# A two-layer decoder in one launch: attention loads issued a group earlier, bf16 q and k stored by the projection, combine in quarters

## The chip, the cores and the metric

The kernel runs on one core of one Trainium2 chip. The metric is the device time of the whole launch in microseconds.

## The reference, cut to what matters

The decoder has six blocks, each added to `x` (2 x 1024 tokens of 256 features, float32): causal self-attention with rotary positions, cross-attention to 77 context rows, a mixture of experts with one expert for each token, wide self-attention (16 heads of 64), cross-attention again, and a block of non-causal self-attention (16 heads of 16) with a mixture of experts that takes two experts for each token.

```
x = x + L0_attn(layernorm(x))            # causal, head size 16
x = x + L0_xattn(layernorm(x), ctx)
x = x + L0_ffn(layernorm(x))             # 1 of 8 experts
x = x + L1_attn(layernorm(x))            # head size 64
x = x + L1_xattn(layernorm(x), ctx)
x = x + L1_ffn(layernorm(x))             # attention, head size 16, then 2 of 8 experts
# each attention: softmax(q k^T * scale) v
# each expert block: out[token] = sum over its experts of weight * expert(token)
```

## The kernel before

The blocks run as stages, one after the other, with a barrier of all engines between two of them. Each stage has its own SBUF tiles and semaphores, and stages hand data on through scratch tensors in DRAM. A narrow attention stage (`a0` causal, `a5` not) works on 8 groups of 4 heads and one batch element; q and k come as three bf16 parts each, in 24 transfers for a group, with one more for the values; TensorE first makes scores by rows, from which VectorE takes each query's maximum, then scores by columns with the maximum subtracted, which ScalarE exponentiates, then the product with the values. The row scores of group g+1 run inside the body of group g, about from its middle on. SyncE issues all loads of group g+1, moves the maxima into the q tile, and exchanges the sums of group g-1 through DRAM, in the order of its program; there are three sets of buffers. The wide attention stage (`a3`) has 16 groups of two heads in two sets of buffers, loads q and k in float32, and ScalarE makes the bf16 copies that the row scores use; `t3` is the projection in front of it. The combine stages fetch each token's expert results by one indirect transfer of GpSimd for each 128 tokens and expert, and VectorE begins when all are there.

Of the kernel before, what the change touches and what calls it, by code (L numbers as in the profile page):

```python
# [25 lines left out]
ALU = mybir.AluOpType  # L26
# [149 lines left out]
def token_stage(nc, G, tag, *, norm, attn=None, resid=None, units=(), rope=False, wide=None,  # L176
                wf=None, bf=None, fscale=None, wv=None, bv=None, heads_group=4, hd=16, outs=None, gate=None,
# [26 lines left out]
    with Stage(nc, tag) as st:  # L204
# [25 lines left out]
        if NS:  # L230
            fo = [st.sb(f"f{p}", [P, USET, C]) for p in range(2)]
        if NS and wide is None:
            rr = [st.sb(f"r{p}", [P, USET, C]) for p in range(2)]
            parts = [st.sb(f"parts{p}", [P, USET, 3, C], BF16) for p in range(2)]
# [97 lines left out]
        with st.block() as block:  # L332
# [33 lines left out]
            @block.gpsimd  # L366
            def _(pool):
                if outs is None and not NS or wide is not None:
# [82 lines left out]
            def _(act):  # L451
                def step(front, back):
# [6 lines left out]
                    if back:  # L459
# [3 lines left out]
                        for s in range(NS):  # L463
# [11 lines left out]
                            else:  # L475

                                if wide is not None:
                                    wait(act, f_out[b], uses * store_per_use)
                                else:
                                    wait(act, parts_ready, c - 1)  # L480
# [23 lines left out]
            def _(dve):  # L504
# [26 lines left out]
                def step(front, middle, back):  # L531
# [700 lines left out]
def narrow_attention_stage(nc, G, tag, *, q, k, v, o, sums, causal=False):  # L1232
# [78 lines left out]
    with Stage(nc, tag) as st:  # L1311
# [17 lines left out]
        ld = [st.sem(f"loaded{p}") for p in range(3)]  # L1329
# [23 lines left out]

        n_ld = len(list(loads(0, 0)))

        with st.block() as block:
            @block.sync
            def _(sp):
                def load(g):

                    p = g % 3
                    wait(sp, pv_done, (g - 2) * NUG)
                    for n, (dst, src) in enumerate(loads(p, g)):
                        if n == (n_ld - 1) // 3 * 2 and g < 3:
                            sp.wait_ge(ones_set[min(p, 1)], 1)
                        sp.dma_start(dst, src).then_inc(ld[p], 16)
# [11 lines left out]
                def exchange(g):  # L1378

                    p = g % 3  # L1380
                    sp.wait_ge(o_copied, 2 * (g + 1))
                    sp.dma_start(sums[0, p % 2].rearrange("(h t) -> h t", h=H), osb[p][hd:P:32, :]).then_inc(sums_out, 16)
                    sp.wait_ge(sums_out, 16 * (g + 1))
                    sp.dma_start(sm[:], sums[0, p % 2].rearrange("(p x) -> p x", p=P)).then_inc(sums_in, 16)
                    sp.wait_ge(rec_done, g + 1)
                    sp.dma_start(sums[1, p % 2].rearrange("(p x) -> p x", p=P), inv[:]).then_inc(inv_out, 16)
                    sp.wait_ge(inv_out, 16 * (g + 1))

                    wait(sp, o_done, g)
                    for h in range(H):  # L1390
                        sp.dma_start(rec[32 * h:32 * h + hd, :],
                                     sums[1, p % 2, h * S:(h + 1) * S].partition_broadcast(hd)).then_inc(inv_in, 16)

                load(0)
# [12 lines left out]
                exchange(NG - 1)  # L1407

            @block.gpsimd
            def _(pool):  # L1410
                for p in (1, 2):
                    for e in range(2):
                        pool.memset(ks[p][64 * e + 32:64 * e + 64, 0], 1.0)
                    pool.drain()
                pool.memset(rec[:], 0.0)
                pool.drain()
                pool.sem_inc(ones_set[1], 1)
                for g in range(NG):
                    p = g % 3

# [14 lines left out]
            def _(pe):  # L1435
# [40 lines left out]
                def run(slot):  # L1476
# [8 lines left out]
                    if pos == 0:  # L1485
                        pe.wait_ge(ld[owner % 3], 16 * n_ld * (owner // 3 + 1))
# [6 lines left out]
                def cols_pair(g, n):  # L1493
# [3 lines left out]
                    p, at = g % 3, g * NPER + n  # L1497
                    if n in (0, UNIT0):
# [63 lines left out]
            def _(act):  # L1562
# [7 lines left out]

                for g in range(NG):
# [90 lines left out]
def wide_attention_stage(nc, G, tag, *, q, k, v, o, sums):  # L1662
# [11 lines left out]
    with Stage(nc, tag) as st:  # L1674
# [20 lines left out]
        ld = [st.sem(f"loaded{p}") for p in range(2)]  # L1695
        vld = [st.sem(f"values_loaded{p}") for p in range(2)]
        mld = [[st.sem(f"max_placed{p}{w}") for w in range(2)] for p in range(2)]
        set_up, cast_done = st.sem("constants_set"), st.sem("cast")
# [9 lines left out]
        with st.block() as block:  # L1708
            @block.sync
            def _(sp):  # L1710

                def load_qk(front):
                    g, p, r = front
                    feats, cols = bass.ds(r * P, P), slice(p * S, (p + 1) * S)

                    wait(sp, st_ready, (g - 1) * 2 * QT)
                    sp.dma_start(kf[p][:], k[feats, cols]).then_inc(ld[p], 16)
                    sp.dma_start(qf[p][:], q[feats, cols]).then_inc(ld[p], 16)

# [41 lines left out]
                def step(front, back):  # L1761
                    if not back:
                        sp.wait_ge(set_up, 1)
                        load_qk(front)
                        load_v(front)
                        place(front, 0)
# [4 lines left out]
                    for w in range(2):  # L1771
                        u = 2 * g + w
                        if w == 0 and front:
                            load_qk(front)
                        if later:
                            store(u - 2, w, *before)
                        if w == 0 and front:
                            load_v(front)
                        if later or w:
                            sums_to_rows(u - 1, 1 - w)  # L1780
                        if w == 0:
                            place(back, 1)
                        elif front:
                            place(front, 0)
# [10 lines left out]
                two_halves_late(sp, n_groups, step)  # L1795
# [4 lines left out]
            def _(pool):  # L1800
# [19 lines left out]
                two_halves_late(pool, n_groups, step)  # L1820

            @block.tensor
            def _(pe):
                pe.wait_ge(set_up, 1)

                def rows_step(piece, w, j):
# [4 lines left out]
                    if w == 0 and j == 0:  # L1831
                        pe.wait_ge(cast_done, 2 * (g + 1))
# [13 lines left out]
                def cols_unit(back, w, i):  # L1846
# [4 lines left out]
                    if i == 0:  # L1851

# [90 lines left out]
                two_halves_late(pe, n_groups, step)  # L1943

            @block.scalar
            def _(act):
# [14 lines left out]
                def cast(piece, which):  # L1961

                    g, p, r = piece
                    dst, src = ((qs, qf), (ks, kf))[which]
                    act.wait_ge(ld[p], 16 * 2 * (r + 1))
                    act.activation(dst[p][:], src[p][:], ACT.Copy).then_inc(cast_done, 1)

                def step(front, back):
                    if not back:
                        for which in range(2):  # L1970
                            cast(front, which)
# [3 lines left out]
                    for w in range(2):  # L1975
                        u = 2 * g + w
                        for i in range(QT):
# [8 lines left out]
                            if w == 0 and front and i in (1, 2):  # L1986
                                cast(front, i - 1)
# [6 lines left out]
                two_halves_late(act, n_groups, step)  # L1994

            @block.vector
            def _(dve):
# [78 lines left out]
                two_halves_late(dve, n_groups, step)  # L2076
# [316 lines left out]
def combine_stage(nc, G, tag, K, results, place, weight, add, out=None):  # L2393

    with Stage(nc, tag) as st:
        got = st.sb("got", [P, K * NT, D])
        fetched, ready, stored = st.sem("fetched"), st.sem("ready"), st.sem("stored")
        X = G["X"]
        with st.block() as block:  # L2399
            @block.gpsimd  # L2400
            def _(pool):
                for t in range(NT):
                    for k in range(K):
# [3 lines left out]
                        ).then_inc(fetched, 16)  # L2407

            @block.vector
            def _(dve):  # L2410
                dve.tensor_tensor(X[:], X[:], add[:], ALU.add)
                dve.drain()
                dve.wait_ge(fetched, 16 * K * NT)
                for k in range(K):
                    for t in range(NT):
                        ins = dve.scalar_tensor_tensor(X[:, t, :], got[:, t * K + k, :], weight[:, k, t:t + 1],  # L2416
                                                       X[:, t, :], ALU.mult, ALU.add)
                        if k == K - 1:
                            ins.then_inc(ready, 1)
                    dve.drain()  # L2420
# [12 lines left out]
def decoder(nc, A, out):  # L2433
# [5 lines left out]
    QKW = nc.dram_tensor("qk_wide_scratch", (2048, T), F32, kind="Internal").ap()  # L2439
    VW = nc.dram_tensor("vw_scratch", (HEADS // 2, P, NT, 2 * 65), F32, kind="Internal").ap()  # L2440
# [16 lines left out]
    with Stage(nc, "g") as g:  # L2457
# [27 lines left out]
        token_stage(nc, G, "t3", norm="ln", resid=G["X"], units=[{}] * 16, wide=QKW, wf=A["wf3"],  # L2485
                    bf=A["bf3"], wv=A["wv3"], bv=A["bv3"], outs=VW, heads_group=2, hd=64)
        wide_attention_stage(nc, G, "a3", q=QKW[0:1024], k=QKW[1024:2048], v=VW, o=OW, sums=SW)
# [76 lines left out]
```

## Time and profile before

| what | value |
|---|---|
| median of 3 runs | 3373.61 us (3369.86 to 3378.38) |
| the profiled execution | 3373.81 us, its span 3372.2 us |
| PE / DVE / ACT / POOL busy | 74% / 47% / 34% / 24% of the span |
| DMA | 305.92 MB, mean 91 GB/s |
| first narrow stage, first load issued | at 162.80 us |
| first narrow stage, first matmul | at 179.65 us |
| token stage before it, last projection matmul | at 139.82 us, 1.89 us long |

Read the busy shares as averages over stages with different limits: TensorE is nearly always at work in the wide attention and the experts, and far less in the causal narrow attention. A wait in the profile is the idle time of one engine just before an instruction, put down to what ended it. A DMA wait named by the tile `a_vs` is the wait for the last transfer of a whole group, because the values are loaded last and all 25 transfers count on one semaphore.

### The profile page before, as it was taken

What the parts mean: (1) busy time and instruction counts of PE and PEld (TensorE: products, weight loads), DVE (VectorE), ACT (ScalarE), POOL (GpSimd) and SP (SyncE); (2) the same over time, 40 slices, a digit from 0 to 9 for tenths busy, and PEclk for the clock granted to TensorE, in tenths of its full rate; (3) what the DMA queues carried; (4) which work ended last, traced back from release to release, by engine and by line L of the source; (5) the groups of instructions that cost most, each with busy time, mean ns of one, the idle gap of its engine ahead of it and who ended that gap; (6) DMA issues with size and microseconds to landing.
All of it is one profiled execution on the core that took longest, in us unless ns stands there. A gap on an engine that the chain in (4) does not pass through costs nothing. (4 is left out here: it accounts for less than half of the span.)

```text
span 3372.2 us, 47408 instructions
## 1 busy us (share of the span) xinstructions
PE 2488.9 (74%) x16056; PEld 1354.3 (40%) x16056; DVE 1584.1 (47%) x2600; ACT 1132.9 (34%) x2025; POOL 808.9 (24%) x646
## 2 busy tenths in 40 slices
PE   4566766485399499599999998856649999509992
PEld 3422322334288466232322332724512222308881
DVE  3765542645233311455555553433858886322222
ACT  1234434141000033244444444123127777201110
POOL 1501011300100200166666666110510111030004
PEclk7868778766699799799999999957869999759996
DMA  3453231441466345222222211453443332145653
GB/s 110 93 60 51 40 58 39 77 80 40 147 202 203 125 141 144 69 62 61 64 64 63 64 58 38 142 84 75 94 59 52 46 50 37 39 156 167 195 184 96
DMA packets 279690, 305.92 MB, mean 91 GB/s; under 512 B 70158, under 2 KB 233908, under 8 KB 279028
## 3 DMA queue, kind: packets, MB, share of 16 engines
q1 hardware_dynamic: 260852, 259.63, 30.8%
q0 software_dynamic: 18688, 44.33, 5.5%
q8 instruction: 90, 1.47, 0.2%
q14 instruction: 60, 0.49, 0.1%
HBM read 206.55 MB, written 96.50 MB: 90 GB/s over the span
## 5 line engine op out<-in xcount | busy, mean ns | idle before, releaser
L1605 DVE TENSOR_REDUCE a_mxw<-a_rows 128x2 f32<-128x1024 f32 (+1 forms) x448 | 481.3, 1106 | 219.8 <-PE a_rows L1454 131.3
L1580 ACT ACTIVATE a_probs<-a_cols 128x512 f32<-128x512 f32 (+3 forms) x896 | 445.7, 550 | 353.5 <-PE a_cols L1454 180.9
L2007 DVE TENSOR_REDUCE a_mxw<-a_rows 128x2 f32<-128x1024 f32 x256 | 313.5, 1225 | 263.0 <-PE a_rows L1836 260.9
L1983 ACT ACTIVATE a_probs<-a_cols 128x1024 f32<-128x1024 f32 x256 | 261.6, 1023 | 257.8 <-PE a_cols L1863 247.9
L1817 POOL TENSOR_TENSOR a_sums<-a_sums,a_probs 128x1024 f32<-128x1024 f32 x128 | 305.4, 2386 | 162.0 <-ACT a_probs L1983 148.9
L1466 PE MATMUL a_rows<-a_ks,a_qs 48*128 48x512 bf16 (+3 forms) x896 | 177.1, 395 | 186.7 <-DMA a_vs<-v_scratch 167.5
L1506 PE MATMUL a_cols<-a_qs,a_ks 50*128 50x512 bf16 (+7 forms) x1792 | 288.1, 378 | 20.8 <-DMA a_qs<-a_nparts 10.7
L2316 PE MATMUL e_psU<-e_xT,e_w 128*128 128x256 f32 x1280 | 287.7, 383 | 20.2 <-DMA e_w<-in_w 10.5
L1859 PE MATMUL a_cols<-a_qf,a_kf 64*128 64x512 f32 x1024 | 272.6, 611 | 18.1 <-ACT a_probs L1983 18.1
L2316 PEld LDWEIGHTS e_psU<-e_xT,e_w 128*128 128x128 f32 x1280 | 244.1, 192 | 59.8 <-issue 26.5
L426 PE MATMUL t_psP<-t_xT,t_wf 128*128 128x256 f32 x1024 | 238.6, 390 | 35.6 <-ACT t_xT L493 13.0
L1534 PE MATMUL a_out<-a_probs,a_vs 128*17 128x256 f32 (+4 forms) x3328 | 263.0, 390 | 0.2 <-ACT a_probs L1580 0.2
L1877 PE MATMUL a_out<-a_probs,a_vs 128*64 128x512 f32 x1024 | 251.1, 612 | 0.0
L426 PEld LDWEIGHTS t_psP<-t_xT,t_wf 128*128 128x128 f32 x1024 | 196.7, 195 | 71.7 <-ACT t_xT L493 9.4
L1817 POOL TENSOR_TENSOR a_sums<-a_probs 128x1024 f32<-128x1024 f32 x64 | 150.2, 2347 | 312.3 <-ACT a_probs L1983 312.3
L403 PE MATMUL t_psY<-t_wo,t_attnT 128*128 128x256 f32 x512 | 143.7, 442 | 103.7 <-DMA t_attnT<-attn_scratch 79.1
L1424 POOL TENSOR_TENSOR a_on<-a_osb,a_rec 128x1024 f32<-128x1024 f32 x16 | 37.6, 2352 | 751.8 <-DMA a_rec<-sums_scratch 751.8
L2329 PE MATMUL e_psD<-e_w,e_h 128*128 128x256 f32 x896 | 206.2, 379 | 0.0
L1466 PEld LDWEIGHTS a_rows<-a_ks,a_qs 48*128 48x128 bf16 x896 | 44.2, 96 | 359.3 <-DMA a_vs<-v_scratch 134.7
L2404 POOL DMA_INDIRECT m_got<-results_scratch,g_place x48 | 53.6, 1116 | 556.1 <-PEq L2399 542.1
L2329 PEld LDWEIGHTS e_psD<-e_w,e_h 128*128 128x128 f32 x896 | 167.3, 190 | 21.2
L403 PEld LDWEIGHTS t_psY<-t_wo,t_attnT 128*128 128x128 f32 x512 | 112.6, 227 | 124.6 <-issue 106.1
(220 smaller groups left out, 2870.4 us busy)
## 6 DMA issues: line engine op xcount, KB each, us to landing
e_w<-in_w SPq DMA_DIRECT2D x72, 512.0 KB
e_w<-in_w SPq DMA_DIRECT2D x32, 1024.0 KB
qk_wide_scratch<-t_f SPq DMA_DIRECT2D x32, 512.0 KB, 2.9
q_scratch<-t_parts POOLq DMA_DIRECT2D x128, 96.0 KB, 2.4
a_qs<-q_scratch SPq DMA_DIRECT2D x192, 64.0 KB
a_ks<-k_scratch SPq DMA_DIRECT2D x192, 64.0 KB
a_qs<-q_scratch SPq DMA_DIRECT2D x96, 128.0 KB
sorted_scratch<-r_zero SPq DMA_DIRECT2D x40, 256.0 KB
```

The costliest lines, as they stand in the source:

```text
L403: mm = pe.matmul(psY[p][:, t, :], ot[p][:, k, t * P:(t + 1) * P], wo[:, k, :], start=(k == 0), stop=(k == kf - 1))
L426: mm = pe.matmul(psP[slot][:, 0:C], wfs[:, k, m * P:(m + 1) * P], xT[p][:, k, :], start=(k == 0), stop=(k == KD - 1))
L1506: return pe.matmul(dst[e][:, 0:512 - c0], ks[p][rows, kind, i // 4, hp, i % 4 * P:(i % 4 + 1) * P], qs[p][rows, kind, w, hp, c0:512], star ...
L1534: mm = pe.matmul(psO[32 * h:32 * h + VC, a:b], vs[p][:, i, h, :], pr[ug % RING][:, h, a:b], start=i == 0, stop=ug + 1 == unit_end[w] and p ...
L1580: act.activation(pr[ug % RING][:, 2 * hp + e, c0:512], psC[(2 * at + e) % 3][:, 0:512 - c0], ACT.Exp, scale=scale).then_inc(ex_done, 1)
L1605: dve.tensor_reduce(mxw[w][:, a, :, hp, t % 4:t % 4 + 1], src[:, :, 0:n], AX.X, ALU.max).then_inc(s_free, 1)
L1817: pool.tensor_tensor(acc[:], acc[:] if n else pr[i - 1][:], pr[i][:], ALU.add).then_inc(added, 1)
L1859: pe.matmul(dst[:, h, :], kf[p][rows, i * P:(i + 1) * P], qf[p][rows, queries], start=True, stop=False)
L1983: act.activation(pr[i][:], psC[i % 2][:], ACT.Exp, scale=scale).then_inc(ex_done, 1)
L2007: dve.tensor_reduce(mxw[:, j % 2, :, j // 2:j // 2 + 1], psR[:], AX.X, ALU.max).then_inc(s_free, 1)
L2316: mm = pe.matmul(psU[n % 4][:, 0:R], ws[p][:, k, m * P:(m + 1) * P], xT[p][:, k, :], start=(k == 0), stop=(k == KD - 1))
L2329: mm = pe.matmul(psD[p][:, t, :], h[p][:, m, t * P:(t + 1) * P], w2s[p][:, m, :], start=(m == 0), stop=(m == NF - 1))
```

## The change

1. Narrow attention: the loads of group g+2, instead of g+1, are issued during group g. They are split into a main part (needed by the row scores) and a rest, with a semaphore each. For group 0 SyncE and ScalarE issue half each; GpSimd issues those of group 1. The exchange of the sums moves from SyncE to GpSimd.
2. Wide attention: the projection stage also makes bf16 copies of q and k on VectorE, and GpSimd stores them; the attention stage loads them two groups ahead, and ScalarE's copies are gone. The waits ahead of the other loads are gone too, since the order on SyncE's queue implies them, and one more round at each end is peeled off the loop.
3. Combine: the gathers count on four semaphores, one for each quarter of the tokens, and VectorE adds a quarter when it is there.

```diff
+def two_halves_peeled(eng, n, step):
+
+    step((0, 0, 0), None)
+    for g in range(3):
+        step((g + 1, (g + 1) % 2, (g + 1) // 2), (g, g % 2, g // 2))
+    with eng.Fori(0, n // 2 - 3) as i:
+        step((2 * i + 4, 0, i + 2), (2 * i + 3, 1, i + 1))
+        step((2 * i + 5, 1, i + 2), (2 * i + 4, 0, i + 2))
+    for g in range(n - 3, n - 1):
+        step((g + 1, (g + 1) % 2, (g + 1) // 2), (g, g % 2, g // 2))
+    step(None, (n - 1, 1, n // 2 - 1))
+
...
+                if wide is not None:
+                    def step(front, back):
+                        if not back:
+                            return
+                        c, p, r = back
+                        for s in range(NS):
+                            b, uses = set_buffer(back, s)
+                            pool.wait_ge(fb_cast, c * NS + s + 1)
+                            dst = wide_b[SETS[s][0] * P:(SETS[s][-1] + 1) * P, bass.ds(c * C, C)]
+                            pool.dma_start(dst.rearrange("(i p) t -> p i t", p=P), fb[b][:]).then_inc(fb_out[b], 16)
+
+                    two_halves(pool, NC, step)
+                    for b in range(2):
+                        pool.wait_ge(fb_out[b], NC * NS // 2 * 16)
                     return
...
+                        for s in range(NS if wide is not None else 0):
+                            b, uses = set_buffer(middle, s)
+                            dve.wait_ge(act_free, c * n_units + SETS[s][-1] + 1)
+
+                            wait(dve, fb_out[b], uses * 16)
+                            dve.tensor_copy(fb[b][:], fo[b][:]).then_inc(fb_cast, 1)
...
-        def loads(p, g):
-
-            for s in range(len(MAIN_PARTS)):
+        def scores_loads(g, kind, which):
+
+            p = g % 3
+            x, t = ((q, qs), (k, ks))[which]
+            for s, parts in enumerate((MAIN_PARTS, REST_PARTS)[kind]):
                 for e in range(2):
                     rows = slice(64 * e + 16 * s, 64 * e + 16 * s + 16)
-                    for kind, parts in enumerate((MAIN_PARTS, REST_PARTS)):
-                        for x, t, part in ((q, qs, parts[s][0]), (k, ks, parts[s][1])):
-                            src = x.rearrange("i g o f t -> i (g o) f t")[part, 2 * g:2 * g + 2]
-                            yield (t[p][rows, kind].rearrange("r a m t -> r (a m) t"),
-                                   src.rearrange("a (m e r) t -> e r (a m) t", e=2, r=16)[e])
-            yield (vs[p][:].rearrange("p (a t) h x -> p a (t h x)", a=2),
-                   v.rearrange("g o p t x -> (g o) p (t x)")[2 * g:2 * g + 2].rearrange("a p x -> p a x"))
-
-        n_ld = len(list(loads(0, 0)))
+                    src = x.rearrange("i g o f t -> i (g o) f t")[parts[which], 2 * g:2 * g + 2]
+                    yield (t[p][rows, kind].rearrange("r a m t -> r (a m) t"),
+                           src.rearrange("a (m e r) t -> e r (a m) t", e=2, r=16)[e])
+
+        def values_load(g):
+
+            return (vs[g % 3][:].rearrange("p (a t) h x -> p a (t h x)", a=2),
+                    v.rearrange("g o p t x -> (g o) p (t x)")[2 * g:2 * g + 2].rearrange("a p x -> p a x"))
+
+        n_main = 2 * 2 * len(MAIN_PARTS)
+        n_rest = n_main + 1
+
+        def load_main(eng, g, which):
+            for dst, src in scores_loads(g, 0, which):
+                eng.dma_start(dst, src).then_inc(main_ld[3 if g == 1 else g % 3], 16)
+
+        def load_rest(eng, g, which):
+            for dst, src in scores_loads(g, 1, which):
+                eng.dma_start(dst, src).then_inc(rest_ld[3 if g == 1 else g % 3], 16)
+            if which == 0:
+                eng.dma_start(*values_load(g)).then_inc(rest_ld[3 if g == 1 else g % 3], 16)
+
+        def loaded(sems, g, n):
+
+            return (sems[3], 16 * n) if g == 1 else (sems[g % 3], 16 * n * (g // 3 + (g % 3 != 1)))
 
         with st.block() as block:
             @block.sync
             def _(sp):
                 def load(g):
 
-                    p = g % 3
+                    if g == 2:
+                        sp.wait_ge(ones_set[1], 1)
                     wait(sp, pv_done, (g - 2) * NUG)
-                    for n, (dst, src) in enumerate(loads(p, g)):
-                        if n == (n_ld - 1) // 3 * 2 and g < 3:
-                            sp.wait_ge(ones_set[min(p, 1)], 1)
-                        sp.dma_start(dst, src).then_inc(ld[p], 16)
+                    for which in range(2):
+                        load_main(sp, g, which)
+                    for which in range(2):
+                        load_rest(sp, g, which)
 
...
+                load_main(sp, 0, 0)
+                load_rest(sp, 0, 0)
                 place(0, 0)
                 for g in range(NG):
-                    if g + 1 < NG:
-                        load(g + 1)
                     if causal:
                         place(g, 1)
-                    if g:
-                        exchange(g - 1)
+                    if g + 2 < NG:
+                        load(g + 2)
                     if not causal:
                         place(g, 1)
                     if g + 1 < NG:
                         place(g + 1, 0)
-                exchange(NG - 1)
 
             @block.gpsimd
             def _(pool):
@@ -1412,11 +1453,33 @@
                     for e in range(2):
                         pool.memset(ks[p][64 * e + 32:64 * e + 64, 0], 1.0)
                     pool.drain()
+                pool.sem_inc(ones_set[1], 1)
+                for which in range(2):
+                    load_main(pool, 1, which)
+                for which in range(2):
+                    load_rest(pool, 1, which)
                 pool.memset(rec[:], 0.0)
                 pool.drain()
-                pool.sem_inc(ones_set[1], 1)
+
+                def exchange(g):
+
+                    p = g % 3
+                    pool.wait_ge(o_copied, 2 * (g + 1))
+                    pool.dma_start(sums[0, p % 2].rearrange("(h t) -> h t", h=H), osb[p][hd:P:32, :]).then_inc(sums_out, 16)
+                    pool.wait_ge(sums_out, 16 * (g + 1))
+                    pool.dma_start(sm[:], sums[0, p % 2].rearrange("(p x) -> p x", p=P)).then_inc(sums_in, 16)
+                    pool.wait_ge(rec_done, g + 1)
+                    pool.dma_start(sums[1, p % 2].rearrange("(p x) -> p x", p=P), inv[:]).then_inc(inv_out, 16)
+                    pool.wait_ge(inv_out, 16 * (g + 1))
+
+                    wait(pool, o_done, g)
+                    for h in range(H):
+                        pool.dma_start(rec[32 * h:32 * h + hd, :],
+                                     sums[1, p % 2, h * S:(h + 1) * S].partition_broadcast(hd)).then_inc(inv_in, 16)
+
                 for g in range(NG):
                     p = g % 3
+                    exchange(g)
...
+                        pe.wait_ge(*loaded(rest_ld, g, n_rest))
...
+                act.wait_ge(ones_set[0], 1)
+                load_main(act, 0, 1)
+                load_rest(act, 0, 1)
...
                 def load_qk(front):
                     g, p, r = front
                     feats, cols = bass.ds(r * P, P), slice(p * S, (p + 1) * S)
-
-                    wait(sp, st_ready, (g - 1) * 2 * QT)
                     sp.dma_start(kf[p][:], k[feats, cols]).then_inc(ld[p], 16)
                     sp.dma_start(qf[p][:], q[feats, cols]).then_inc(ld[p], 16)
 
+                def load_rows(front):
+
+                    g, p, r = front
+                    feats, cols = bass.ds(r * P, P), slice(p * S, (p + 1) * S)
+                    sp.dma_start(qs[p][:], qb[feats, cols]).then_inc(rld[p], 16)
+                    sp.dma_start(ks[p][:], kb[feats, cols]).then_inc(rld[p], 16)
+
                 def load_v(front):
                     g, p, r = front
-                    wait(sp, pv_done, (g - 1) * 2 * QT)
                     sp.dma_start(vs[p][:].rearrange("p t x -> p (t x)"),
                                  v[bass.ds(r, 1), :, p * QT:(p + 1) * QT, :].rearrange("g p t x -> p (g t x)")
                                  ).then_inc(vld[p], 16)
@@ -1760,9 +1833,11 @@
 
                 def step(front, back):
                     if not back:
-                        sp.wait_ge(set_up, 1)
+                        load_rows(front)
                         load_qk(front)
                         load_v(front)
+                        load_rows((1, 1, 0))
+                        sp.wait_ge(set_up, 1)
                         place(front, 0)
                         return
                     g, p, r = back
@@ -1770,17 +1845,19 @@
                     before = (1 - p, r if p else r - 1)
                     for w in range(2):
                         u = 2 * g + w
+                        if later:
+                            store(u - 2, w, *before)
+                        if later or w:
+                            sums_to_rows(u - 1, 1 - w)
+
                         if w == 0 and front:
                             load_qk(front)
-                        if later:
-                            store(u - 2, w, *before)
-                        if w == 0 and front:
                             load_v(front)
-                        if later or w:
-                            sums_to_rows(u - 1, 1 - w)
                         if w == 0:
                             place(back, 1)
                         elif front:
+                            if not isinstance(g, int) or g + 2 < n_groups:
+                                load_rows((g + 2, p, r + 1))
                             place(front, 0)
                         if later or w:
                             sums_from_rows(u - 1, 1 - w)
@@ -1792,7 +1869,7 @@
                         spread_inverses(u, 1)
                         store(u, 1, p, r)
 
-                two_halves_late(sp, n_groups, step)
+                two_halves_peeled(sp, n_groups, step)
...
-                def cast(piece, which):
-
-                    g, p, r = piece
-                    dst, src = ((qs, qf), (ks, kf))[which]
-                    act.wait_ge(ld[p], 16 * 2 * (r + 1))
-                    act.activation(dst[p][:], src[p][:], ACT.Copy).then_inc(cast_done, 1)
-
                 def step(front, back):
                     if not back:
-                        for which in range(2):
-                            cast(front, which)
                         return
...
-                            if w == 0 and front and i in (1, 2):
-                                cast(front, i - 1)
...
-        fetched, ready, stored = st.sem("fetched"), st.sem("ready"), st.sem("stored")
+        fetched = [st.sem(f"fetched{q}") for q in range(4)]
+        ready, stored = st.sem("ready"), st.sem("stored")
         X = G["X"]
         with st.block() as block:
             @block.gpsimd
@@ -2404,20 +2474,21 @@
                         pool.indirect_dma_start(
                             got[:, t * K + k, :], None, results,
                             bass.IndirectOffsetOnAxis(ap=place[:, k * NT + t:k * NT + t + 1], axis=0)
-                        ).then_inc(fetched, 16)
+                        ).then_inc(fetched[t // QUARTER], 16)
 
             @block.vector
             def _(dve):
                 dve.tensor_tensor(X[:], X[:], add[:], ALU.add)
                 dve.drain()
-                dve.wait_ge(fetched, 16 * K * NT)
-                for k in range(K):
-                    for t in range(NT):
-                        ins = dve.scalar_tensor_tensor(X[:, t, :], got[:, t * K + k, :], weight[:, k, t:t + 1],
-                                                       X[:, t, :], ALU.mult, ALU.add)
-                        if k == K - 1:
-                            ins.then_inc(ready, 1)
-                    dve.drain()
+                for q in range(4):
+                    dve.wait_ge(fetched[q], 16 * K * QUARTER)
+                    for k in range(K):
+                        for t in range(q * QUARTER, (q + 1) * QUARTER):
+                            ins = dve.scalar_tensor_tensor(X[:, t, :], got[:, t * K + k, :], weight[:, k, t:t + 1],
+                                                           X[:, t, :], ALU.mult, ALU.add)
+                            if k == K - 1:
+                                ins.then_inc(ready, 1)
+                        dve.drain()
```

## Rows read from the trace of the kernel before

**Rows 1.** Waits by engine, whole span, then 170 to 960 us: total us, times, longest.

```profile
PE a_rows L1466 <- DMA a_vs<-v_scratch: 167.5, 15, 37.9
ACT a_qs L1966 <- DMA a_qf<-qk_wide_scratch: 83.5, 15, 23.0
...
PE a_rows L1466 <- DMA a_vs<-v_scratch: 119.4, 8, 37.9
```

**Rows 2.** Busy us by stretch (us, PE, PEld, DVE, ACT, POOL, PEclk, DMA, GB/s).

```profile
250.00:350.00 100.00, 65.70 (x951) 28.91 (x943) 48.55 (x64) 45.52 (x105) 8.84 (x10) 0.83 0.35 50
...
1720.00:2080.00 360.00, 338.55 (x1750) 109.92 (x1752) 206.47 (x227) 169.69 (x185) 241.13 (x103) 0.98 0.19 57
```

**Rows 3.** Chain that ended last, its end (start us, us, what).

```profile
3352.05 2.55 DMA m_got<-results_scratch,g_place
3354.89 2.07 DVE g_X L2416 x5
...
3363.86 3.96 DVE g_X L2416 x10
```

More of the change, by code:

```diff
@@ L231, in token_stage @@
             fo = [st.sb(f"f{p}", [P, USET, C]) for p in range(2)]
+        if wide_b is not None:
+            fb = [st.sb(f"fb{p}", [P, USET, C], BF16) for p in range(2)]
+            fb_out = [st.sem(f"fb_stored{p}") for p in range(2)]
+            fb_cast = st.sem("fb_cast")
         if NS and wide is None:
@@ L367, in _ @@
             def _(pool):
-                if outs is None and not NS or wide is not None:
+                if outs is None and not NS:
+                    return
+                if wide is not None:
+                    def step(front, back):
+                        if not back:
+                            return
+                        c, p, r = back
[7 more added lines that the diff above has]
+                        pool.wait_ge(fb_out[b], NC * NS // 2 * 16)
                     return
@@ L478, in step @@
                                     wait(act, f_out[b], uses * store_per_use)
+                                    wait(act, fb_cast, c * NS + s - 1)
                                 else:
@@ L1328, in narrow_attention_stage @@
             masks_set = st.sem("masks_set")
-        ld = [st.sem(f"loaded{p}") for p in range(3)]
+        main_ld = [st.sem(f"main_loaded{p}") for p in range(4)]
+        rest_ld = [st.sem(f"rest_loaded{p}") for p in range(4)]
         mld = [[st.sem(f"max_placed{p}{w}") for w in range(2)] for p in range(3)]
@@ L1376, in place @@
                                          nparts[w][TR // 2 * e:TR // 2 * (e + 1), i, :]).then_inc(mld[p][w], 16)
[L1378 to L1394, printed above, removed]
+                load_main(sp, 0, 0)
+                load_rest(sp, 0, 0)
                 place(0, 0)
                 for g in range(NG):
-                    if g + 1 < NG:
-                        load(g + 1)
                     if causal:
                         place(g, 1)
-                    if g:
-                        exchange(g - 1)
+                    if g + 2 < NG:
+                        load(g + 2)
                     if not causal:
@@ L1497, in cols_pair @@
                     p, at = g % 3, g * NPER + n
+                    if n == 0:
+                        pe.wait_ge(*loaded(rest_ld, g, n_rest))
                     if n in (0, UNIT0):
@@ L1659, in _, with wide_attention_stage @@
                 invert_sums(NG - 1)
-def wide_attention_stage(nc, G, tag, *, q, k, v, o, sums):
+def wide_attention_stage(nc, G, tag, *, q, k, qb, kb, v, o, sums):
     hd = 64
@@ L1695, in wide_attention_stage @@
         ld = [st.sem(f"loaded{p}") for p in range(2)]
+        rld = [st.sem(f"rows_loaded{p}") for p in range(2)]
         vld = [st.sem(f"values_loaded{p}") for p in range(2)]
         mld = [[st.sem(f"max_placed{p}{w}") for w in range(2)] for p in range(2)]
-        set_up, cast_done = st.sem("constants_set"), st.sem("cast")
+        set_up = st.sem("constants_set")
         s_ready, s_free = st.sem("rows_ready"), st.sem("rows_free")
@@ L1851, in cols_unit @@
                     if i == 0:
+                        if w == 0:
+                            pe.wait_ge(ld[p], 16 * 2 * (r + 1))
                         pe.wait_ge(mld[p][w], 16 * 4 * (r + 1))
@@ L1941, in step @@
                         add_sums(u, 1, (u + 1) * ROWS)
-                two_halves_late(pe, n_groups, step)
+                two_halves_peeled(pe, n_groups, step)
             @block.scalar
@@ L1992, in step @@
                         copy_sums(u)
-                two_halves_late(act, n_groups, step)
+                two_halves_peeled(act, n_groups, step)
             @block.vector
@@ L2074, in step @@
                         normalize(u, 1, g)
-                two_halves_late(dve, n_groups, step)
+                two_halves_peeled(dve, n_groups, step)
 def n_pieces(K):
@@ L2483, in decoder @@
         combine_stage(nc, G, "m2", 1, RE[0:n_pieces(1) * R, :], place[0], weight[0], G["Y"])
-        token_stage(nc, G, "t3", norm="ln", resid=G["X"], units=[{}] * 16, wide=QKW, wf=A["wf3"],
+        token_stage(nc, G, "t3", norm="ln", resid=G["X"], units=[{}] * 16, wide=QKW, wide_b=QKB, wf=A["wf3"],
                     bf=A["bf3"], wv=A["wv3"], bv=A["bv3"], outs=VW, heads_group=2, hd=64)
-        wide_attention_stage(nc, G, "a3", q=QKW[0:1024], k=QKW[1024:2048], v=VW, o=OW, sums=SW)
+        wide_attention_stage(nc, G, "a3", q=QKW[0:1024], k=QKW[1024:2048], qb=QKB[0:1024], kb=QKB[1024:2048], v=VW, o=OW, sums=SW)
         token_stage(nc, G, "t4", norm="ln", attn=(OW, A["wo3"], A["bo3"]), resid=G["X"], units=units(Q16),
```

10 lines of the change are left out of this document (6 added, 4 removed).

## The prediction

> The change acts in three places, each with its own limit. In the causal narrow attention TensorE stands still for late loads: 119.4 us in 8 waits, the first of 37.9 us at the start of the stage, so 81.5 us inside the loop [rows 1]. TensorE is busy only 66 of 100 us there and DMA is at 0.35 with 50 GB/s [rows 2], so neither bandwidth nor another engine stands behind the wait: loads issued a group earlier should hide it. I count 75 us. The granted clock is 0.83 there against 0.98 where TensorE never stops [rows 2]; with fewer stops part of that comes back, some 15 us. The last narrow stage has the other 48.1 us (167.5 less 119.4) [rows 1], mostly its start, so 10 us inside the loop. At both starts the row scores now wait for the main half only, issued by two engines: first load to first matmul was 16.9 us (162.80 to 179.65), and I take off 8 us twice.
>
> In the wide attention ScalarE waits 83.5 us for q and k [rows 1], but TensorE is busy 338.6 of 360 us [rows 2]: only the late first exponentials of a group reach the path. I count 25 us, with a shorter start. Against it, the projection before it must cast and store bf16 copies: 5 us lost.
>
> The combine's additions began 3354.89 us in and ran 12.9 us, all of it behind the last gather [rows 3]; with quarters only the last one remains, 9 us less here and 4 in the first combine.
>
> Sum: 75 + 15 + 10 + 16 + 25 - 5 + 13 = 149 us, so 3225 us. The range is 3175 to 3290 us, as the regained clock and the returning waits are the soft terms.
>
> The strongest way to a slower kernel: the bf16 stores stretch the projection, and GpSimd's exchanges and SyncE's longer load bursts delay the maxima in every group by more than the loads gained, which would end near 3400 us. Chances: faster 0.95, within 0.3% 0.02, slower 0.03.

## The result and the profile after

The kernel now takes 3206.7 us (median of 4 runs, 3199.1 to 3210.68) against 3375.99 us (median of 4, 3369.86 to 3381.52). The ratio is 0.9496, with a 95% interval of 0.9476 to 0.9517. The profiled execution has a span of 3208.8 us against 3372.2, so 163.4 us are to be found in the trace.

I cut both traces at the first matmul of each stage; the wait before a stage's first matmul counts to the stage before it. These are the stages that moved, in us, and the same cut of every experiment below:

| kernel | median | ratio to before (95% interval) | causal narrow | wide | last narrow | second cross-attention |
|---|---|---|---|---|---|---|
| before | 3375.99 | 1 | 404.3 | 738.4 | 431.5 | 114.3 |
| after | 3206.7 | 0.9496 (0.9476 to 0.9517) | 320.8 | 689.6 | 421.8 | 121.7 |
| loads one group ahead | 3211.17 | 0.9518 (0.9486 to 0.9551) | 323.1 | 690.0 | 418.8 | 120.7 |
| exchange on SyncE | 3234.19 | 0.9584 (0.9548 to 0.9620) | 313.8 | 689.9 | 451.4 | 126.0 |
| both of these | 3242.22 | 0.9611 (0.9577 to 0.9645) | 357.4 | 690.0 | 416.0 | 121.5 |
| both, and one wait for all 25 transfers | 3280.68 | 0.9718 (0.9695 to 0.9741) | 384.9 | 690.5 | 421.0 | 122.9 |
| wide stage and its projection as before | 3257.61 | 0.9658 (0.9615 to 0.9701) | 321.6 | 739.8 | 419.6 | 121.1 |
| bf16 rows loaded one group ahead | 3286.53 | 0.9707 (0.9680 to 0.9734) | 320.2 | 768.8 | 422.4 | 124.9 |
| two spare copies a group on ScalarE | 3202.59 | 0.9462 (0.9436 to 0.9488) | 321.1 | 690.0 | 422.3 | 118.9 |

Each ratio is to the runs of the kernel before that were timed beside that kernel. Their median was 3375.99 us beside the change, 3382.25 beside the last two rows, 3377.76 beside the row with one wait, and 3376.70 beside the other four.

Of the 163.4 us, the causal stage gave 83.5, the wide stage 48.9, the last narrow stage 9.7, the first combine 4.8 (280.4 to 275.6 us from the experts' first matmul to the next projection's first), and the end of the kernel behind the last matmul 10.0 (67.45 to 57.45 us). The stages in front of the three self-attentions, which hold the wait for their first load, gave 4.7, 4.5 and 4.0 us. The second cross-attention, whose code is the same, took 7.4 us more.

The waits of TensorE in the profile after, over the whole span, then from 1284.5 to 1973.9 us, the wide stage (engine, line and what it waited for: total us, times, longest):

```profile
PE a_rows L1529 <- DMA a_ks<-k_scratch: 66.0, 2, 33.1
...
PE a_rows L1913 <- DVE a_mxw L2075: 23.4, 42, 1.3
PE a_rows L1913 <- DMA a_ks<-qk_wide_bf_scratch: 13.9, 1, 13.9
```

The first row answers the first of [rows 1]: 15 waits became 2, one at the start of each narrow stage, and none in their loops. Before, the wide stage also stopped twice in each of 14 groups for ScalarE; the rows of before, 1381 to 2119 us, first the wait at its start and then these two:

```profile
PE a_rows L1836 <- ACT a_ks L1966: 18.8, 1, 18.8
PE a_cols L1859 <- ACT a_probs L1983: 18.1, 14, 1.9
PE a_rows L1836 <- ACT a_lsb L1959: 17.6, 14, 1.3
```

Only the first has a successor after (the 13.9 us at the start); the 18.1 and the 17.6 us are gone. Both were waits for ScalarE: for an exponential, and for the copy of the sums out of PSUM. ScalarE itself waited for a load once in each of these groups, in the same stretch of before:

```profile
ACT a_qs L1966 <- DMA a_qf<-qk_wide_scratch: 60.4, 14, 4.9
```

Busy time of whole stages (stretch and its length, then PE, PEld, DVE, ACT, POOL, the granted clock, DMA share, GB/s), the causal stage and the wide stage, first before, then after:

```profile
179.65:583.95 404.30, 274.50 (x3601) 114.71 (x3601) 189.56 (x248) 175.45 (x401) 35.21 (x40) 0.79 0.32 48
1380.88:2119.31 738.43, 652.15 (x3360) 210.30 (x3361) 407.68 (x448) 326.11 (x352) 455.63 (x192) 0.95 0.20 60
```

```profile
175.28:496.05 320.77, 260.06 (x3601) 108.54 (x3601) 188.58 (x248) 175.13 (x401) 75.15 (x115) 0.87 0.26 61
1284.34:1973.92 689.58, 636.99 (x3360) 208.21 (x3361) 415.26 (x448) 301.43 (x321) 459.78 (x192) 0.96 0.24 78
```

These are the stages of which [rows 2] showed pieces. The same matmuls took 14.4 us less in the causal stage and 15.2 us less in the wide stage, while the granted clock rose from 0.79 to 0.87 and from 0.95 to 0.96; I put this down to the clock. The rest of the 83.5 and 48.9 us is idle time that is gone, in the causal stage net of an end that became 6 us longer.

The end of the chain of waits after (start, us, what):

```profile
3199.27 2.81 DMA m_got<-results_scratch,g_place
3202.10 0.48 DVE g_X L2487
...
3204.72 0.79 DVE g_X L2487 x2
```

Where 12.9 us of additions stood behind the last gather in [rows 3], 3.4 us stand now (3202.10 to 3205.51).

### The profile page after: what moved, and what is told of

The parts are those of the page before. It is cut to its first block and busy times, and to the rows that moved or that the text cites. A ratio compares the mean times of both kernels' runs of the same rounds, so it can differ in the third digit from the quotient of the medians.

```text
span 3208.8 us, 47429 instructions
## 1 busy us (share of the span) xinstructions
PE 2470.8 (77%) x16056; PEld 1352.3 (42%) x16056; DVE 1611.6 (50%) x2632; ACT 1106.8 (34%) x1993; POOL 923.3 (29%) x840
## 5 line engine op out<-in xcount | busy, mean ns | idle before, releaser
L1571 PE MATMUL a_cols<-a_qs,a_ks 50*128 50x512 bf16 (+7 forms) x1792 | 280.9, 367 | 22.4 <-ACT a_probs L1648 11.5
L328 POOL DMA_DIRECT2D q_scratch<-t_parts x128 | 80.7, 636 | 231.8 <-DVE t_parts L640 231.0
```

What stands on the lines that cost most here:

```text
L1571: return pe.matmul(dst[e][:, 0:512 - c0], ks[p][rows, kind, i // 4, hp, i % 4 * P:(i % 4 + 1) * P], qs[p][rows, kind, w, hp, c0:512], star ...
```

## Why the loads of the causal stage were late

SyncE's own instructions in the kernel before, in the third group of the causal stage (start, us, what):

```profile
252.49 0.53 SPq L1382 DMA_DIRECT2D sums_scratch<-a_osb  x1
254.36 0.36 SPq L1384 DMA_DIRECT2D a_sums<-sums_scratch  x1
270.39 0.34 SPq L1386 DMA_DIRECT2D sums_scratch<-a_inverses  x1
271.82 1.72 SPq L1391 DMA_DIRECT2D a_rec<-sums_scratch  x4
273.59 2.81 SPq L1375 DMA_DIRECT2D a_qs<-a_nparts  x4
276.44 0.44 SPq L1366 DMA_DIRECT2D a_qs<-q_scratch  x1
...
288.09 0.43 SPq L1366 DMA_DIRECT2D a_vs<-v_scratch  x1
```

TensorE stopped for 14.60 us here, and SyncE waited for the inverses in all 8 groups (SyncE's waits from 179.65 to 583.95 us):

```profile
293.43 0.29 PE L1466 MATMUL a_rows<-a_ks,a_qs 48*128 48x128 bf16 x2 [14.60 <-DMA a_vs<-v_scratch]
```

```profile
SPq L1386 <- DVE a_inverses L1634: 104.3, 8, 18.1
```

Three things lie in a row. SyncE stood from 254.4 to 270.4 for VectorE's inverses, an instruction that VectorE reaches late in its own program. Only then came the next maxima and the loads. Issuing the 25 transfers took 12.1 us (276.44 to 288.52). And TensorE waited for the last of them, though its first row scores need half of them. The experiments take these apart.

### Loads one group ahead again

```diff
                 for g in range(NG):
+                    if g and g + 1 < NG:
+                        load(g + 1)
                     if causal:
                         place(g, 1)
-                    if g + 2 < NG:
-                        load(g + 2)
```

> The changed kernel, but in both narrow attention stages SyncE issues the loads of group g+1 at the top of group g, as the kernel before did; the exchange of the sums stays on GpSimd and the two semaphores for main and rest stay. Theory A, the distance of two groups is what hides the loads: TensorE waits for k or v again in each of the five steady groups of the causal stage, 5 to 15 us each, and the kernel takes 25 to 80 us more than 3206.7. Rival B, the loads were late because SyncE stood in the exchange (it waited 102.7 us there for the inverses) and because the row scores waited for the last of 25 transfers: then with the exchange gone from SyncE one group ahead is enough, the waits stay under 2 us each and the kernel is within 10 us of 3206.7.

The kernel took 3211.17 us, a ratio of 0.9518 (0.9486 to 0.9551), which can't be told from the 0.9496 (0.9476 to 0.9517) of the change. The causal stage took 323.1 us against 320.8. Its waits of TensorE:

```profile
PE t_psY L435 <- DMA t_attnT<-attn_scratch: 33.7, 1, 33.7
PE a_rows L1529 <- DMA a_ks<-k_scratch: 32.8, 1, 32.8
```

Only the start of the stage and the start of the next are left. Distance, on which my prediction rested, is not needed as the rest of the change stands; theory A falls in this form.

### The exchange back on SyncE

```diff
                     if g + 2 < NG:
                         load(g + 2)
+                    if g:
+                        exchange(g - 1)
                     if not causal:
                         place(g, 1)
                     if g + 1 < NG:
                         place(g + 1, 0)
+                exchange(NG - 1)
```

GpSimd's exchange is taken out, and it clears the tile of inverses ahead of its loads instead of behind them.

> The changed kernel, but the exchange of the sums is back on SyncE, behind the loads of group g+2; loads stay two groups ahead. Theory A (distance): no load wait returns, and since the exchange at the end of each narrow stage ran some 6 us faster on SyncE (27.8 against 33.8 us before the next stage's first matmul), the kernel is 5 to 12 us faster than 3206.7. Rival B (SyncE's order is the cause): waits of TensorE for loads or for the placed maxima of 5 us or more in each causal group return, 30 us or more in all.

3234.19 us, 0.9584. Neither theory had this right. The causal stage ran in 313.8 us, 7 us less than after the change and without a wait for loads; 4.9 of the 7 us are its end, from the last matmul to the next stage's first (33.8 to 28.9 us). So either of the two, distance or the move of the exchange, is enough there. But the last narrow stage took 451.4 us, 29.6 more. There, TensorE waited for VectorE's maxima, and VectorE for the sums (waits of the two engines, 2326 to 2777 us):

```profile
PE a_rows L1531 <- DVE a_mxw L1675: 31.8, 23, 4.5
```

```profile
DVE a_inverses L1704 <- DMA a_sums<-sums_scratch: 62.4, 6, 34.1
```

The 34.1 us are the stage's end, where the changed kernel waits 35.2 us too; the other five waits, 28.3 us, it does not have. SyncE's program in one group of that stage shows why the sums came late:

```profile
2551.66 2.67 SPq L1434 DMA_DIRECT2D a_qs<-a_nparts  x4
2563.04 2.68 SPq L1402 DMA_DIRECT2D a_qs<-q_scratch  x6
...
2573.27 2.81 SPq L1406 DMA_DIRECT2D a_ks<-k_scratch  x6
2576.12 0.54 SPq L1441 DMA_DIRECT2D sums_scratch<-a_osb  x1
```

The loads of two groups ahead first wait for the old values to be used up (SyncE waited for that in five groups, 42.0 us in all and 8.7 at most), then take 13 us to issue, and the exchange stands behind both. In the causal stage the inverses come late in VectorE's program, so the delay was free; in the other VectorE asks early.

### Both back

Loads one group ahead and the exchange on SyncE, in the order of the kernel before: the two edits above together, with `exchange(g - 1)` behind the first `place`.

> The changed kernel with both of these undone: loads one group ahead and the exchange on SyncE. What remains of the change in the narrow stages is the split into main and rest with a semaphore each, and the start on three queues. If distance and order together made the waits, the five steady waits of 14 to 17 us in the causal stage return, less what the split saves: issuing the second half of the 25 transfers took 6 us, so some 8 us each, 40 us in all, and the clock term on top; 3245 to 3265 us. If the split and the start were the cause, it stays within 10 us of 3206.7.

3242.22 us, 0.9611, three microseconds under the expected span's low end. The causal stage took 357.4 us, and its five waits are back at 5.2 to 7.1 us each:

```profile
PE a_rows L1531 <- DMA a_ks<-k_scratch: 63.5, 6, 32.9
```

Less the start of 32.9, that is 30.6 us in five waits, where the kernel before had 75.2 in five. The two undone parts together are worth 36.6 us of this stage (357.4 less 320.8), each alone at most 2.3. In the loop it is 41.1 us, since the stage's end is 4.5 us shorter with the exchange on SyncE (29.3 against 33.8 us).

### And one wait for all transfers

```diff
                     if pos == 0:
                         pe.wait_ge(*loaded(main_ld, owner, n_main))
+                        pe.wait_ge(*loaded(rest_ld, owner, n_rest))
```

> The kernel with loads one group ahead and the exchange on SyncE (3242 us, causal stage 357.4 us, five waits of 5.2 to 7.1 us for loads), and now TensorE's first row score of a group waits for all 25 transfers again, main and rest. The start on three queues and the order main before rest stay. If the split is what made 14.7 us of wait into 6.1, the five waits go back to about 14 us, the causal stage to 395 to 405 us, and the kernel to about 3285 us. If the order of the transfers or the start on three queues made the difference, the waits stay under 8 us and the kernel within 8 us of 3242.

3280.68 us, 38.5 more than without this one line, and the causal stage took 384.9 us, 27.5 more. The rest lies outside that stage: the stages in front of the two narrow ones, which hold the wait for the first group, took 3.8 and 4.6 us more (135.1 and 136.7 us), and the last narrow stage 5.0 us more. TensorE's waits in the causal stage:

```profile
PE a_rows L1531 <- issue: 62.2, 5, 13.6
PE a_rows L1531 <- DMA a_ks<-k_scratch: 36.6, 1, 36.6
```

The profile books the five waits as "issue", since no single releaser came last by its record; the instructions show what it was. SyncE, then TensorE:

```profile
272.76 2.79 SPq L1402 DMA_DIRECT2D a_qs<-q_scratch  x6
...
281.86 2.81 SPq L1406 DMA_DIRECT2D a_ks<-k_scratch  x6
```

```profile
286.56 0.29 PE L1531 MATMUL a_rows<-a_ks,a_qs 48*128 48x128 bf16 x2 [11.32 <-issue]
```

TensorE goes on 1.9 us after the last transfer was issued (284.67), and the wait is 12.4 us in the mean against 6.1 with the split. So the split is what made the difference: 27.5 of the 46.9 us that "both back" keeps. The other 19.4 us (404.3 less 384.9) are what is left of the change here: the start on three queues, which hid the first two of the seven waits in the loop (3.89 and 2.33 us), the new order of transfers, and the clock. They were not taken apart, and against them stands an end that is 1.5 us longer than before (29.3 against 27.8 us). The stage stayed 10 us under the low end expected.

## Why the wide stage became faster

### The wide part undone

The wide stage and its projection are replaced by those of the kernel before; the rest of the change stays.

> The changed kernel with the wide attention and its projection as they were before: float32 loads one group ahead, the bf16 copies made by ScalarE, no bf16 store, the loop not peeled. If the two traces are read rightly the wide stage goes back from 689.6 to about 738 us and the projection from 200.8 to 205, so the kernel takes 45 to 55 us more than 3206.7. If instead most of the 48.9 us was an effect of the clock or of chance between two profiles, it takes under 30 us more.

3257.61 us, 50.9 more, and the wide stage took 739.8 us against 738.4 before and 689.6 after: undone by itself, this part gives back what its stage had gained. The two waits of before return, here from 1286 to 2026 us:

```profile
PE a_cols L1901 <- ACT a_probs L2025: 18.2, 14, 1.8
PE a_rows L1878 <- ACT a_lsb L2001: 17.6, 14, 1.3
```

ScalarE's instructions in one group of that kernel show what both go back to (in brackets the idle time just before, and what ended it):

```profile
1535.28 1.06 ACT L2008 ACTIVATE a_qs<-a_qf 128x1024 bf16<-128x1024 f32 x1 [4.33 <-DMA a_qf<-qk_wide_scratch]
1536.25 1.00 ACT L2025 ACTIVATE a_probs<-a_cols 128x1024 f32<-128x1024 f32 x1
1537.15 1.05 ACT L2008 ACTIVATE a_ks<-a_kf 128x1024 bf16<-128x1024 f32 x1
```

ScalarE stands 4.3 us for a load, and exponentials and the copy of the sums that are due stand behind it. Two costs are in this, the wait and the copies' 2.1 us.

### Two copies added back, without the wait

```diff
+                            if w == 0 and front and i in (1, 2):
+                                act.activation(spare[i - 1][:], kf[p][:], ACT.Copy)
                             if i == 3 and (later or w):
```

> The changed kernel with work added: in each group of the wide attention but the last, ScalarE copies the current group's float32 k twice (128x1024, 1.1 us each) into two bf16 tiles that nobody reads, at the places in its program where the copies stood in the kernel before, and without waiting for a load. ScalarE waited 60.4 us for the loads in 14 groups (4.3 us each) and spent about 2.2 us a group on the copies. If the wait for the load was the cost (C1), the added copies cost little, under 12 us of the 50 that the wide part of the change is worth. If the copies' own 2.2 us were enough to hold up exponentials and the sums (C2), the wide stage loses 25 us or more.

3202.59 us, 0.9462 (0.9436 to 0.9488): nothing lost. The wide stage took 690.0 us against 689.6, with ScalarE's work up by 25 us:

```profile
1280.43:1970.44 690.01, 637.28 (x3360) 208.27 (x3361) 415.66 (x448) 326.61 (x351) 459.69 (x192) 0.96 0.24 78
```

```profile
1510.64 1.05 ACT L2058 ACTIVATE a_spare<-a_kf 128x1024 bf16<-128x1024 f32 x1
1511.61 1.02 ACT L2054 ACTIVATE a_probs<-a_cols 128x1024 f32<-128x1024 f32 x1
1512.53 1.05 ACT L2058 ACTIVATE a_spare<-a_kf 128x1024 bf16<-128x1024 f32 x1
```

The copies fit in ScalarE's idle time, and TensorE's two waits for ScalarE did not come back. So of the two costs it was not the copies. That it was the wait is what is left, and fits the rows above; the new order of the loads on SyncE and the waits taken out there were not undone by themselves.

### bf16 rows, but loaded one group ahead

```diff
                         if w == 0 and front:
+                            load_rows(front)
                             load_qk(front)
                             load_v(front)
...
                         elif front:
-                            if not isinstance(g, int) or g + 2 < n_groups:
-                                load_rows((g + 2, p, r + 1))
                             place(front, 0)
```

The early load of the second group's rows in the first step is taken out as well.

> The changed kernel, but in the wide attention the bf16 q and k of group g+1 are loaded right before its float32 q and k, one group ahead instead of two. No engine makes copies. Theory C, what paid is that ScalarE no longer stands in its program for a load and makes two copies in each group: the rows are first needed some 14 us behind the issue of their loads, so TensorE waits for them under 1 us a group and the wide stage stays at 690 us, the kernel within 8 us of 3206.7. Rival D, the early load is what paid: TensorE waits for the bf16 rows in most of 15 groups, 1.5 us or more each, and the wide stage takes 20 us or more longer.

3286.53 us, 79.8 more, and 0.9707 against 0.9496 in ratio: theory C fell by a wide margin. The wide stage took 768.8 us, 30 more than before the change (waits of TensorE, and the whole stage):

```profile
PE a_rows L1911 <- DMA a_ks<-qk_wide_bf_scratch: 54.8, 14, 4.8
```

```profile
1286.13:2054.95 768.82, 664.90 (x3360) 214.21 (x3361) 418.40 (x448) 301.15 (x321) 459.54 (x192) 0.92 0.22 70
```

The wait for the load, 3.9 us a group, has moved from ScalarE to TensorE. I had taken the distance to the first use from the kernel before, where the loads stand ahead of the store of the output. In the changed order they stand behind it:

```profile
1544.42 0.34 SPq L1831 DMA_DIRECT2D attn_wide_scratch<-a_on  x1
1544.85 0.57 SPq L1812 DMA_DIRECT2D sums_wide_scratch<-a_lsb  x1
1545.63 0.35 SPq L1791 DMA_DIRECT2D a_qs<-qk_wide_bf_scratch  x1
1546.17 0.34 SPq L1792 DMA_DIRECT2D a_ks<-qk_wide_bf_scratch  x1
```

```profile
1549.40 0.39 PE L1911 MATMUL a_rows<-a_ks,a_qs 64*128 64x512 bf16 x2 [3.85 <-DMA a_ks<-qk_wide_bf_scratch]
1549.63 1.81 PE L1936 MATMUL a_cols<-a_qf,a_kf 64*128 64x512 f32 x4
```

Four of the float32 matmuls behind the wait took 1.81 us where the same four take 1.02 elsewhere in the stage: the granted clock was 0.56 from 1549.40 to 1552.30 us, and 1.00 from 1541 to 1549. Over the stage PE was busy 27.9 us more (664.9 less 637.0) at a granted clock of 0.92. Wait and clock, 54.8 and 27.9, come to 82.7 us where the stage took 79.2 more. So taking ScalarE out of the way is not enough: the bf16 rows must also be asked for earlier than this. That it takes two groups is not shown. SyncE had nothing to issue from 1537.14 to 1544.42 us, while it stood for the output's store, and TensorE was ready for these rows at 1545.55. The same loads one group ahead but in front of that store, as in the kernel before, would have gone out some 8 us earlier and, by an estimate from the 3.8 us that they took here from issue to first use, landed in time; that order was not run.

## Why the prediction was right, and which steps were not

The forecast was 3225 us, in a range of 3175 to 3290; 3206.7 was measured. The direction and range held, and the main cause is the one it rested on: engines stood still for q and k whose loads landed too late. In the causal attention stage TensorE's seven waits for them in the loop, 81.5 us, went to none, and that stage gave 83.5 of the 163.4 us between the two profiles. With the earlier issue and the exchange's move off SyncE both undone, and TensorE waiting for all 25 transfers of a group again, it went from 320.8 us back to 384.9, against 404.3 before. In the wide attention stage a wait for the same kind of load, 4.3 us a group and 60.4 us in all, stood in ScalarE's program ahead of work that TensorE waited for. The part of the change that took it out is worth 50.9 us: that is what the kernel lost with this part alone undone.

- **Causal loop, 90 us forecast with the clock's share: right in size, wrong in its reason.** The stage gave 83.5 us. Its end became 6 us longer (27.8 to 33.8 us from the last matmul to the next stage's first), so the loop gave 89.5: 75 of idle time and 14.4 of shorter matmuls, where 75 and 15 were forecast. The forecast said that issuing the loads a group earlier would hide the waits. With the loads put back to one group ahead and all else kept, the stage took 323.1 us against 320.8, and no wait came back. So the size is in part luck: it came from a remedy that was enough here but not needed, beside two others to which the forecast gave no share in the loop. Three parts carry the gain. Letting TensorE wait for half of the 25 transfers is worth 27.5 us (384.9 to 357.4). Then either the earlier issue or the exchange's move off SyncE gives another 36.6 us (357.4 to 320.8); the second of the two adds nothing. The start on three queues, the new order of transfers and the clock give the other 19.4, not separated further. The step that failed took a wait of TensorE for a load as a matter of distance. It did not look at SyncE, which stood 104.3 us for VectorE's inverses ahead of those loads, nor at TensorE's wait for all 25 transfers where it needs 12 at first.
- **Last narrow stage, 10 us in its loop: held for the stage, too low for the loop.** The stage gave 9.7 us, the loop 16.3, as 6.6 us were lost at the stage's end. Here the parts do not add up alike: with the exchange on SyncE and the loads two groups ahead it took 451.4 us, 20 us more than before the change, since the exchange stood behind 13 us of issuing.
- **The two starts, 8 us each: mis-sized.** They gave 4.7 and 4.0 us. From the first load to the first matmul the time went from 16.9 to 11.8 us in the causal stage (163.45 to 175.28). ScalarE issued its half from 167.97 on, after VectorE had filled the ones in the k tile, so the half that ScalarE issued went out last and TensorE waited for it. Nearly all of the gain is the smaller count: with the exchange on SyncE and loads one group ahead, making TensorE wait for all 25 transfers again cost the two starts 3.8 and 4.6 us.
- **Wide stage, 25 us: half of what it was.** It gave 48.9 us, and undoing it with its projection alone cost 50.9. The forecast counted late exponentials (18.1 us of waits by TensorE) and a shorter start (4.9 us, which lies in the stage in front of it). It missed that ScalarE's copy of the sums stood behind the same load (17.6 us more), and 15.2 us of shorter matmuls. It did not say whether the copies or the wait was the cost; two copies a group added back cost 0.4 us of stage, so it was not the copies, and the wait is what is left. Loading the bf16 rows one group ahead, behind the output's store, cost 79.8 us: TensorE then waited 54.8 us for them.
- **The projection's extra work, 5 us lost: did not come.** Its stage went from 205.3 to 200.8 us, of which 4.9 are the wide stage's earlier start (18.8 to 13.9 us), though DMA went from 147 to 189 GB/s in it. VectorE, busy 36.7 of 205 us before, had room for the casts.
- **Combines, 13 us: held.** The first gave 4.8 us, the second, at the end of the kernel, 10.0.
- **The way to a slower kernel** had two parts. The bf16 stores stretched nothing. GpSimd's exchange delayed no maxima (TensorE waited 4.2 and 6.4 us for them in the two narrow stages, 3.6 and 7.0 before). Its cost stands at the end of the two narrow stages, which grew by 6.0 and 6.6 us; with the exchange alone back on SyncE they were 4.9 and 4.2 us shorter again. SyncE's longer load bursts did harm only in that last kernel: there the exchange stood behind them, and the last narrow stage took 29.6 us longer than after the change.
- Not forecast: the second cross-attention took 7.4 us more with the same code. Over nine traces it took 114.3 to 126.0 us, and the first one 112.4 to 119.8, so this part moves from kernel to kernel without a change of its own; the granted clock in it was 0.69 before and 0.61 after. What sets it is open.

The Trainium skill, in "DMA: Bandwidth & Descriptors", section "Anatomy of one DMA — SWDGE (gpsimd) path", states that DMA engines do not wait on semaphores, and that any such wait happens on the issuing sequencer before dispatch. The traces agree: in one group of the kernel before, 16.0 us of waiting for the inverses stood on SyncE ahead of loads that had nothing to do with them. Its section "Rules for kernel authors" says that spreading transfers over several issuing engines saves only the sequencer's issue time. The start of the causal stage agrees as far as it goes: SyncE issued 25 transfers in 12.2 us before, and 13 in 5.9 us after.

## What to carry to other kernels

When an engine waits for a load, look first at when the load was issued and at what its issuing engine stood for just before. A wait in the program of an engine that issues or serves several things is paid by all that stands behind it: the wait can cost while the work beside it is free. Give the first consumer a semaphore of its own that counts only what it needs. Two remedies for one wait need not add, and one of them alone can hurt a neighbouring stage, so undo them one at a time and together.

## What the runs showed of the hardware

- One transfer of 64 KB took SyncE 0.43 us to issue, 0.47 us from one to the next, so that 25 of them are a term of 12 us in the order of its program.
- In the wide stage with the bf16 rows loaded late, TensorE stopped 14 times for 3.5 to 4.8 us. Behind one such stop of 3.9 us the granted clock was 0.56, mostly the lower of its two levels, against 1.00 in the 8 us ahead of it, and four float32 matmuls took 1.81 us against 1.02. Matmuls took 27.9 us longer over the stage, beside 54.8 us of waits.
- The same four steps of the exchange and the product took 9.3 us from the end of the output's copy to GpSimd's product when SyncE issued them (556.77 to 566.05), and 11.3 us when GpSimd did (462.95 to 474.22). From GpSimd's last store to the next stage's first load it took 5.6 us before and 10.2 us after, and 7.7 us with the exchange alone back on SyncE; what these 4.6 us are is open.
